# A codebook kernel on one core: twelve groups of GpSimd gathers take new places among the gathers for the down weights

## The chip, the cores and the metric

The kernel runs on one core of one Trainium2 chip. The metric is the device time of one execution in microseconds (us). A profiled execution also gives a trace, from which every row below is taken; its span runs from the first to the last instruction, and L405 is line 405 of the kernel.

## The reference

The input is one sequence of 2048 tokens with 512 features. First comes a small sequence model (input projection, four layers with a convolution written as a damped, rotated scan and a feed-forward part, output projection), added to the input and normalised. Then comes a feed-forward block whose three weight matrices are stored as indices into a codebook of 8192 entries of 8 numbers:

```python
def _dequant(codebook, idx):
    return codebook[idx].reshape(idx.shape[0], -1)
Wg = _dequant(codebook, idx_gate)      # 1376 x 512
Wu = _dequant(codebook, idx_up)        # 1376 x 512
Wd = _dequant(codebook, idx_down)      # 512 x 1376
g = jnp.einsum('bsh,ih->bsi', x, Wg)
u = jnp.einsum('bsh,ih->bsi', x, Wu)
h = jax.nn.silu(g) * u
return jnp.einsum('bsi,hi->bsh', h, Wd)
```

Its result is added to the input of the block and normalised. All of it is float32, and the kernel keeps that precision by splitting each operand into a high and a low part and multiplying three of the four combinations.

## The kernel before, in words

The inner dimension of 1376 is cut into 11 tiles, ten of 128 rows and one of 96. Tile k has two **units**: unit 2k is its gate half, unit 2k+1 its up half. A loop over k = 0 to 9 multiplies the tokens by the weights of tile k (`hidden`) and meanwhile makes the weights of tile k+1.

Weights are made from indices in two ways.

- **On the engines, by quads.** A quad is four columns of codebook entries for 128 rows. SyncE (SP) broadcasts the quad's indices to all partitions (`spread_parts`, L303), VectorE compares them with a counter into a one-hot matrix (`one_hots`, L1067, 4 instructions), TensorE multiplies that by the codebook (`candidates`, 8 matmuls), VectorE picks the right one of 16 candidates (`choose`, L1085), and after every fourth quad TensorE adds the picks up in a bank (`add_up`). A quad thus passes SP, VectorE, TensorE, VectorE and back to SP, whose next broadcast waits for `chosen_made` of five quads earlier. There are 304 quads.
- **By gathers of GpSimd (POOL).** Each indirect DMA fetches 128 entries of 32 bytes. A gather for a unit of gate or up weights (`gather_up`, L394) is a **group** of 16 such DMAs, and spares that unit a quarter of its quads. Twelve units have one (`POOLED`: units 0, 1, 3, 5, 7, 9, 10, 11, 13, 15, 17, 19). The down weights of tile k come wholly by gathers (`gather_down`, L405), in four parts of 16 DMAs each (12 in the last tile). All in all GpSimd issues 192 DMAs for groups and 688 for down rows.

GpSimd works through one list in order, so a DMA whose wait isn't over holds back all behind it. The list is written by `UP_AFTER` (L51): group n stands ahead of down part `UP_AFTER[n]`, where part 4k+q is part q of tile k.

```python
for part in range(TILES * KT + 1):
    for n, after in enumerate(UP_AFTER):
        if after == part:
            gather_up(n)
    if part < TILES * KT:
        gather_down(part // KT, part % KT)
```

Two waits hold this list back. A group has two buffers to go to (`UPS`), so group n waits until TensorE has turned group n-2 into its bank (`turn_up`, then the semaphore `summed`). The down rows have three buffers (`RING`), so the first part of tile k waits until TensorE has turned tile k-3 (`turn_down`, L934, semaphore `turned_down`), besides its indices in `idx_down` (`refill` on SP). TensorE in its turn waits for `up_in` before it turns a group and for `down_in` before it turns a tile.

A loop has 28 quads (24 for k = 4). TensorE turns the group of unit 2k+3 near the end of loop k, and the group of unit 10 in the middle of loop 4. In loops with odd k, `down` also multiplies the activations of two tiles by their down weights. The last tile, the last down products and the output follow the loops, without quads.

Of the kernel before, what the change touches and what calls it, by code (L numbers as in the profile page):

```python
# [25 lines left out]
def build(nc, a, out):  # L26
# [21 lines left out]

    BOTH = (0, 5)
    POOLED = sorted([2 * k + 1 for k in range(FULL)] + [2 * k for k in BOTH])  # L50
    UP_AFTER = (0, 0, 4, 7, 13, 17, 20, 24, 25, 26, 30, 33)  # L51

    def place_of(unit):

# [110 lines left out]
    with ctx:  # L165
# [197 lines left out]
        def _(pool):  # L363
# [45 lines left out]
# [3 lines that stand above are left out]
# [1048 lines left out]
```

How the kernel before makes its waits and increments, by code:

```python
            def spread_parts(quad):  # L293
                unit, turn, part = ORDER[quad]
                n, slot = unit // 2, unit % 2 * UNIT + TURNS * part + turn
                nw = width(quad)
                sp.wait_ge(s[f"parts_out{n % 3}"], 32 * (n // 3 + 1))
                if quad >= BCS:
                    sp.wait_ge(s["chosen_made"], quad - BCS + 1)
                whole = parts[n] if n < FULL else parts_rest
                src = whole[slot:slot + 1].rearrange("o m j p -> o (m j p)").to_broadcast([P, 8 * nw])
                sp.dma_start(bc[quad % BCS][:, 0:8 * nw], src).then_inc(s[f"bc_in{quad % BCS}"], 16)
# [1 line left out]
            def parts_out(k):  # L305
                sp.wait_ge(s["parts_kept"], k + 1)
                whole, nw = (parts[k], P) if k < FULL else (parts_rest, REST)
                for m in range(2):
                    sp.dma_start(whole[:, m, :, :], parts_t[k % 3][:, m, 0:nw]).then_inc(s[f"parts_out{k % 3}"], 16)
# [1 line left out]
            def refill(k):  # L311
                columns = JD if k < FULL else REST // CS
                done = k - IRING
                sp.wait_ge(s[f"down_in{done % RING}"], 16 * KT * JD * (done // RING + 1))
                sp.wait_ge(s["index_down_in"], 16 * done + 16)
                place = k % IRING * JD
                sp.dma_start(idx_down[:, :, place:place + columns], idn[:, :, k * JD:k * JD + columns]).then_inc(s["index_down_in"], 16)
# [115 lines left out]
            def keep_parts(k, src):  # L434
                act.wait_ge(s["parts_turned"], k + 1)
                if k >= 3:
```

## Time and profile before

| | |
|---|---|
| time, three runs | 2094.59, 2096.34, 2099.14 us; median 2096.34 us |
| profiled execution | 2097.55 us, its span 2095.8 us |
| mean granted TensorE clock | 0.790 of full speed |
| TensorE busy with matmuls | 1297.6 us, 62% of the span |
| VectorE busy | 995.5 us, 47% |
| GpSimd busy | 873.9 us, 42%: 895 instructions, 880 of them gathers |
| DMA moved | 93.59 MB, 45 GB/s over the span |

The trace is read with these views: the page of the execution with its span in 40 slices of 52 us; the waits (who waited for whom); the instructions of one source line; the timeline (start and length in us, and in brackets the idle time before it and what ended it; "remote" is a release that no instruction of the profile shows, "issue" is idle time without a wait); and the windows, which give for stretches of the span each engine's busy time in us, its number of instructions as (x28), and the granted clock.

### The profile page before, as it was taken

To read this page: it belongs to the slowest core of one execution; us is meant where nothing else is said; L and a number is where in the kernel's file an instruction comes from. 1 tells how busy PE (TensorE), PEld (TensorE's weight loads), DVE (VectorE), ACT (ScalarE), POOL (GpSimd) and SP (SyncE) were. 2 spreads that over 40 slices of the span, in tenths; PEclk is the share of its full clock that TensorE was granted. 3 is DMA by queue.
4 is the path that set the end of the run, shared out by engine and by line. 5 is a ranking of instruction groups with operands and counts; after the bars stand their busy time and mean duration, and the time that the engine had idled before them with its cause. 6 is when DMAs were issued, how large, how long until landed. Compare 5 with 4: busy or idle time off the path is not lost.

```text
span 2095.8 us, 16819 instructions
## 1 busy us (share of the span) xinstructions
PE 1297.6 (62%) x5595; PEld 890.4 (42%) x5595; DVE 995.5 (47%) x2158; ACT 259.6 (12%) x393; POOL 873.9 (42%) x895
## 2 busy tenths in 40 slices
PE   1127998129962883891495783593694122599998
PEld 1014443006641661660374561372472010477886
DVE  0028896117840660760473561371482010478875
ACT  0002787013000000000000000000000000000013
POOL 6730377752077047047205547217217777000000
PEclk6558999559985895895797986696796555699999
DMA  7002111001220111220121221121121010112212
GB/s 146 4 7 48 42 43 25 3 3 42 85 55 9 56 57 14 73 75 5 44 64 40 62 66 16 35 63 24 42 84 31 8 13 8 36 60 92 76 51 81
DMA packets 96972, 93.59 MB, mean 45 GB/s; under 512 B 53549, under 2 KB 57909, under 8 KB 96886
## 3 DMA queue, kind: packets, MB, share of 16 engines
q1 hardware_dynamic: 64692, 83.86, 13.6%
q0 software_dynamic: 28160, 3.66, 3.6%
q10 hardware_dynamic: 4034, 4.98, 0.8%
q8 instruction: 46, 0.75, 0.1%
q14 instruction: 40, 0.33, 0.0%
HBM read 87.53 MB, written 4.90 MB: 44 GB/s over the span
## 4 chain that ended last, share of the span: by engine, by line
PE 44%; another core or an unknown queue 40%; DVE 8%; issue 6%; ACT 1%; DMA 0%; DVEq 0%; SPq 0%; ACTq 0%
PE cand L658 23%; PE bank L658 21%; DVE one_hot L1067 4%; DVE chosen L1085 1%; DVE work L1043 1%; PE cand L838 0%; DVE work L1333 0%; DVE h L1287 0%; DMA work<-in_L_ffn_idx_up 0%; ACT x L510 0%; ACT xt L446 0%; DVE x L1043 0%; ACT x1t_hi L514 0%; DVE prod L1043 0%
## 5 line engine op out<-in xcount | busy, mean ns | idle before, releaser
L658 PE MATMUL cand<-one_hot,book 128*128 128x512 f32 (+1 forms) x2432 | 673.4, 421 | 446.0 <-DVE one_hot L1067 224.8
L1067 DVE TENSOR_SCALAR one_hot<-bc,low_of 128x512 fp32r<-128x512 uint16 (+1 forms) x1216 | 503.1, 476 | 618.8 <-remote 527.3
L405 POOL DMA_INDIRECT stage_down<-in_L_ffn_codebook,idx_down x688 | 670.4, 974 | 260.2 <-issue 209.3
L658 PEld LDWEIGHTS cand<-one_hot,book 128*128 128x128 f32 x2432 | 477.9, 202 | 643.1 <-issue 284.8
L394 POOL DMA_INDIRECT stage_up<-in_L_ffn_codebook,idx_up x192 | 201.4, 1049 | 648.7 <-PE bank L658 586.7
L1085 DVE SCALAR_TENSOR_TENSOR chosen<-bc,high_of,cand 128x512 f32<-128x512 uint16 (+1 forms) x304 | 221.0, 727 | 137.2 <-remote 113.8
L658 PE MATMUL bank<-x1t_hi,w 128*128 128x512 f32 (+1 forms) x704 | 251.8, 413 | 36.0 <-issue 35.9
L658 PEld LDWEIGHTS bank<-x1t_hi,w 128*128 128x128 f32 (+1 forms) x704 | 138.5, 197 | 77.6 <-issue 46.8
L658 PE MATMUL bank<-x1t_lo,w 128*128 128x512 f32 (+1 forms) x352 | 143.2, 407 | 19.6 <-issue 19.6
L658 PE MATMUL bank<-chosen,adder 128*32 128x512 f32 (+1 forms) x608 | 102.5, 604 | 45.4 <-issue 45.4
L603 ACT ACTIVATE prod<-bank 128x512 f32<-128x512 f32 (+1 forms) x44 | 26.3, 599 | 788.4 <-remote 508.3
L610 ACT ACTIVATE act_hi<-prod 128x512 fp32r<-128x512 f32 x40 | 25.3, 633 | 562.7 <-DVE prod L1043 513.8
L658 PE MATMUL bank<-wd,act_hi 128*128 128x512 f32 x272 | 84.5, 392 | 3.1 <-DVE x L1043 3.1
L658 PEld LDWEIGHTS bank<-x1t_lo,w 128*128 128x128 f32 (+1 forms) x352 | 68.9, 196 | 36.5 <-issue 21.5
L1043 DVE TENSOR_TENSOR x<-x,bank 128x512 f32<-128x512 f32 x76 | 51.9, 683 | 51.6 <-PE bank L658 28.8
L838 PE MATMUL cand<-ident,x 128*128 128x128 f32 x64 | 13.8, 354 | 94.2 <-issue 61.7
L658 PEld LDWEIGHTS bank<-wd,act_hi 128*128 128x128 f32 x272 | 50.8, 188 | 15.6 <-DVE x L1043 4.8
L838 PEld LDWEIGHTS cand<-ident,x 128*128 128x128 f32 x64 | 9.1, 176 | 107.1 <-issue 68.5
L658 PE MATMUL bank<-wd,act_lo 128*128 128x512 f32 x136 | 53.2, 391 | 0.0
L658 PEld LDWEIGHTS bank<-chosen,adder 128*32 128x32 f32 x608 | 16.0, 108 | 82.3 <-issue 79.8
L658 PE MATMUL bank<-xt,wint 128*128 128x512 f32 x32 | 16.9, 675 | 50.7 <-DVE cols L1043 48.2
L1043 DVE TENSOR_TENSOR prod<-prod,bank 128x512 f32<-128x512 f32 (+1 forms) x44 | 29.9, 680 | 20.3 <-PE bank L658 20.3
(182 smaller groups left out, 807.6 us busy)
## 6 DMA issues: line engine op xcount, KB each, us to landing
bc<-index_parts SPq DMA_DIRECT2D x272, 256.0 KB
stage_down<-in_L_ffn_codebook,idx_down POOLq DMA_INDIRECT x688
bc<-index_parts_rest SPq DMA_DIRECT2D x32, 192.0 KB
x<-in_L_attn_x ACTq DMA_DIRECT2D x4, 1024.0 KB, 5.9
out_x<-x SPq DMA_DIRECT2D x16, 256.0 KB, 2.0
stage_up<-in_L_ffn_codebook,idx_up POOLq DMA_INDIRECT x192
index_parts<-parts_t SPq DMA_DIRECT2D x20, 32.0 KB, 1.9
w_in<-in_L_attn_W ACTq DMA_DIRECT2D x2, 256.0 KB
```

The costliest lines, as they stand in the source:

```text
L394: pool.indirect_dma_start(stage_up[n % UPS][:, j * CS:(j + 1) * CS], None, a["L0_ffn_codebook"], bass.IndirectOffsetOnAxis(ap=idx_up[:, pl ...
L405: pool.indirect_dma_start(stage_down[k % RING][:, q, j * CS:(j + 1) * CS], None, a["L0_ffn_codebook"], bass.IndirectOffsetOnAxis(ap=idx_do ...
L603: act.activation(prod[0:n, c % 2, :], bank[0][0:n, :], ACT.Silu).then_inc(s["gate_silu"], 1)
L610: act.activation(act_of(k)[0][0:n, c * C:(c + 1) * C], prod[0:n, c % 2, :], ACT.Copy).then_inc(s["act_hi_made"], 1)
L658: return pe.matmul(dst, lhs, rhs, start=start, stop=stop)
L838: done = pe.transpose(turned_x1[tile % 2][:, k * P:(k + 1) * P], x[:, tile, k * P:(k + 1) * P], ident[:, :])
L1043: return v.tensor_tensor(o, x0, x1, op)
L1067: done = v.tensor_scalar(one_hot[quad % 2][:, q, 0:nw], bc[quad % BCS][:, 0:nw], low_of[:, q:q + 1], None, ALU.is_equal)
L1085: v.scalar_tensor_tensor(chosen[quad % CHOSEN][:, 0:nw], bc[quad % BCS][:, nw:2 * nw], high_of[:, 0:1], cand[cand_of(quad)][:, 0:nw], ALU. ...
```

## The change

One line changes. Groups 3 to 11 stand ahead of other down parts; groups 0, 1 and 2, the DMAs themselves, their buffers and their waits stay.

```diff
-    UP_AFTER = (0, 0, 4, 7, 13, 17, 20, 24, 25, 26, 30, 33)
+    UP_AFTER = (0, 0, 4, 8, 12, 16, 20, 22, 24, 28, 32, 36)
```

The instructions of TensorE, VectorE, ScalarE and SyncE stand in the same order as before. On GpSimd three places of the list matter; `stage_up0` and `stage_up1` are the buffers of the groups, `stage_down0` to `stage_down2` those of the down rows, and x16 counts DMAs that stand in a row.

The first place is GpSimd's list from the group of unit 5 (in `stage_up1`) over that of unit 7 (in `stage_up0`) to that of unit 9. Before:

```order
L394 DMA stage_up1<-in_L0_ffn_codebook,idx_up 128x8 x16
L405 DMA stage_down1<-in_L0_ffn_codebook,idx_down 128x8 x16
L405 DMA stage_down2<-in_L0_ffn_codebook,idx_down 128x8 x64
L405 DMA stage_down0<-in_L0_ffn_codebook,idx_down 128x8 x16
L394 DMA stage_up0<-in_L0_ffn_codebook,idx_up 128x8 x16
L405 DMA stage_down0<-in_L0_ffn_codebook,idx_down 128x8 x48
L405 DMA stage_down1<-in_L0_ffn_codebook,idx_down 128x8 x16
L394 DMA stage_up1<-in_L0_ffn_codebook,idx_up 128x8 x16
```

Now:

```order
L394 DMA stage_up1<-in_L0_ffn_codebook,idx_up 128x8 x16
L405 DMA stage_down2<-in_L0_ffn_codebook,idx_down 128x8 x64
L394 DMA stage_up0<-in_L0_ffn_codebook,idx_up 128x8 x16
L405 DMA stage_down0<-in_L0_ffn_codebook,idx_down 128x8 x64
L394 DMA stage_up1<-in_L0_ffn_codebook,idx_up 128x8 x16
```

The last part of tile 1 (16 into `stage_down1`) now precedes the group of unit 5; the first part of tile 3 (16 into `stage_down0`), which stood ahead of the group of unit 7, follows it; the first part of tile 4 (the second 16 into `stage_down1`) now follows the group of unit 9.

The second place is the list from the group of unit 10 over those of units 11 and 13 to that of unit 15 and the down rows behind it. Before:

```order
L394 DMA stage_up0<-in_L0_ffn_codebook,idx_up 128x8 x16
L405 DMA stage_down2<-in_L0_ffn_codebook,idx_down 128x8 x64
L394 DMA stage_up1<-in_L0_ffn_codebook,idx_up 128x8 x16
L405 DMA stage_down0<-in_L0_ffn_codebook,idx_down 128x8 x16
L394 DMA stage_up0<-in_L0_ffn_codebook,idx_up 128x8 x16
L405 DMA stage_down0<-in_L0_ffn_codebook,idx_down 128x8 x16
L394 DMA stage_up1<-in_L0_ffn_codebook,idx_up 128x8 x16
L405 DMA stage_down0<-in_L0_ffn_codebook,idx_down 128x8 x32
L405 DMA stage_down1<-in_L0_ffn_codebook,idx_down 128x8 x32
```

Now:

```order
L394 DMA stage_up0<-in_L0_ffn_codebook,idx_up 128x8 x16
L405 DMA stage_down2<-in_L0_ffn_codebook,idx_down 128x8 x32
L394 DMA stage_up1<-in_L0_ffn_codebook,idx_up 128x8 x16
L405 DMA stage_down2<-in_L0_ffn_codebook,idx_down 128x8 x32
L394 DMA stage_up0<-in_L0_ffn_codebook,idx_up 128x8 x16
L405 DMA stage_down0<-in_L0_ffn_codebook,idx_down 128x8 x64
L394 DMA stage_up1<-in_L0_ffn_codebook,idx_up 128x8 x16
L405 DMA stage_down1<-in_L0_ffn_codebook,idx_down 128x8 x64
```

Half of tile 5 (`stage_down2`) moves behind the group of unit 11, the whole of tile 6 (`stage_down0`) stands behind that of unit 13, and the whole of tile 7 (`stage_down1`) behind that of unit 15.

The third place is the end of the list, from the group of unit 17 (`stage_up0`) over that of unit 19 (`stage_up1`). Before:

```order
L394 DMA stage_up0<-in_L0_ffn_codebook,idx_up 128x8 x16
L405 DMA stage_down1<-in_L0_ffn_codebook,idx_down 128x8 x32
L405 DMA stage_down2<-in_L0_ffn_codebook,idx_down 128x8 x16
L394 DMA stage_up1<-in_L0_ffn_codebook,idx_up 128x8 x16
L405 DMA stage_down2<-in_L0_ffn_codebook,idx_down 128x8 x48
L405 DMA stage_down0<-in_L0_ffn_codebook,idx_down 128x8 x64
L405 DMA stage_down1<-in_L0_ffn_codebook,idx_down 128x8 x48
```

Now:

```order
L394 DMA stage_up0<-in_L0_ffn_codebook,idx_up 128x8 x16
L405 DMA stage_down2<-in_L0_ffn_codebook,idx_down 128x8 x64
L394 DMA stage_up1<-in_L0_ffn_codebook,idx_up 128x8 x16
L405 DMA stage_down0<-in_L0_ffn_codebook,idx_down 128x8 x64
L405 DMA stage_down1<-in_L0_ffn_codebook,idx_down 128x8 x48
```

Behind the last group stand 112 DMAs instead of 160: three parts of tile 8 (48 into `stage_down2`) now precede it.

## Rows read from the trace of the kernel before

**Rows 1.** The page: the span in 40 slices, TensorE, GpSimd, granted clock.

```profile
PE   1127998129962883891495783593694122599998
POOL 6730377752077047047205547217217777000000
PEclk6558999559985895895797986696796555699999
```

**Rows 2.** The waits, whole span: for what GpSimd's gathers wait.

```profile
POOL stage_up L394 <- PE bank L658: 586.7, 9, 108.6
...
POOL stage_down L405 <- PE bank L934: 50.8, 1, 50.8
```

**Rows 3.** The instructions of line 394 (groups): who waited for them (nobody listed).

```profile
who waited for it (us, times):
busy tenths in 40 slices 5000303000030030030002330011011000000000
```

**Rows 4.** The page's costliest groups of instructions: the gathers for down rows.

```profile
L405 POOL DMA_INDIRECT stage_down<-in_L_ffn_codebook,idx_down x688 | 670.4, 974 | 260.2 <-issue 209.3
```

**Rows 5.** Timeline of VectorE within 1592 to 1756 us.

```profile
1624.53 1.85 DVE L1067 TENSOR_SCALAR one_hot<-bc,low_of 128x512 fp32r<-128x512 uint16 x4 [29.87 <-remote]
1660.93 0.75 DVE L1085 SCALAR_TENSOR_TENSOR chosen<-bc,high_of,cand 128x512 f32<-128x512 uint16 x1 [34.55 <-remote]
```

**Rows 6.** Timeline of TensorE within 1597 to 1630 us.

```profile
1602.04 0.58 PE L658 MATMUL bank<-x1t_lo,w 128*128 128x512 f32 x1 [1.52 <-issue]
1604.15 0.59 PE L658 MATMUL bank<-x1t_hi,w 128*128 128x512 f32 x1 [1.53 <-issue]
```

**Rows 7.** The DMA view of 1600 to 1660 us: all that moved.

```profile
DMA packets 1537, 0.21 MB, mean 3 GB/s; under 512 B 1536, under 2 KB 1536, under 8 KB 1536
```

**Rows 8.** Windows from one turned group to the next: units 3, 5, 7, 9, 10, 11, 13, 15, 17, 19.

```profile
core 0: us, PE busy (x) PEld busy (x) DVE busy (x) ACT busy (x) POOL busy (x), PEclk, DMA share, GB/s
574.30:755.20 180.90, 114.97 (x501) 82.78 (x504) 82.89 (x169) 7.35 (x12) 78.74 (x80) 0.80 0.18 44
755.20:907.10 151.90, 98.43 (x420) 68.05 (x419) 72.11 (x153) 5.47 (x10) 61.82 (x64) 0.81 0.19 50
907.10:1094.30 187.20, 112.58 (x502) 82.05 (x501) 82.74 (x168) 7.88 (x13) 77.96 (x80) 0.79 0.17 42
1094.30:1161.30 67.00, 44.36 (x211) 32.13 (x210) 32.49 (x68) 2.33 (x4) 31.60 (x32) 0.82 0.20 49
1161.30:1222.80 61.50, 43.00 (x203) 31.07 (x204) 30.96 (x66) 3.06 (x5) 31.92 (x32) 0.83 0.22 54
1222.80:1403.40 180.60, 120.27 (x503) 85.14 (x502) 82.09 (x167) 7.96 (x13) 79.06 (x80) 0.79 0.18 43
1403.40:1558.10 154.70, 97.94 (x424) 68.45 (x427) 72.47 (x153) 5.54 (x10) 62.11 (x64) 0.80 0.19 50
1558.10:1869.60 311.50, 131.06 (x502) 89.16 (x502) 82.32 (x167) 7.80 (x13) 169.72 (x176) 0.65 0.12 26
1869.60:1955.90 86.30, 85.01 (x424) 62.81 (x427) 71.29 (x153) 5.66 (x10) 0.00 (x0) 1.00 0.27 81
```

**Rows 9.** The same windows, picks of line 1085 alone: the quads of each.

```profile
1094.30:1161.30 67.00, 8.89 (x12) 0.82 0.20 49
...
1869.60:1955.90 86.30, 20.65 (x28) 1.00 0.27 81
```

**Rows 10.** Windows: the lone 16 gathers, 64 in the layers, after the last.

```profile
497.00:574.30 77.30, 71.26 (x315) 50.57 (x313) 61.34 (x132) 4.67 (x8) 15.90 (x16) 0.98 0.29 84
236.90:336.90 100.00, 95.47 (x365) 46.80 (x364) 95.34 (x170) 84.25 (x110) 80.52 (x64) 1.00 0.18 43
...
1783.80:1810.00 26.20, 6.45 (x12) 3.56 (x12) 3.72 (x9) 0.00 (x0) 0.04 (x1) 0.50 0.01 1
```

**Rows 11.** GpSimd's groups of instructions within 236.9 to 336.9 us.

```profile
L405 POOL DMA_INDIRECT stage_down<-in_L_ffn_codebook,idx_down x48 | 59.8, 1246 | 14.6 <-issue 14.6
```

**Rows 12.** Timeline of TensorE about 1244 us: tile 5's down rows turned.

```profile
1243.86 0.60 PE L934 MATMUL bank<-ident,stage_down 128*128 128x128 f32 x4
```

## The prediction, made before the changed kernel ran

> **What bounds the kernel now.** I read the page first. In its 40 slices [rows 1] GpSimd and TensorE are busy in turns: where GpSimd stands at 7, TensorE mostly stands at 2 to 4 and its granted clock falls to 5 or 6 tenths; where GpSimd stands at 0, TensorE stands at 8 or 9 with the clock at 9. GpSimd's gathers are off any chain of results, yet the kernel advances mainly between them.
>
> The waits say who holds whom. GpSimd waits nine times, 586.7 us in all, for TensorE to turn a group, and once 50.8 us for a turned tile of down rows [rows 2]. Nobody is listed as waiting for a group [rows 3]. So the gathers come in time already, and placing them nearer to the dates at which buffers come free shortens no wait of TensorE. What remains is what gathers do to their neighbours.
>
> The timelines show that. Within the long run of gathers after 1582 us VectorE sits 29.87 us before one quad's comparison and 34.55 us before its pick [rows 5]; two matmuls without a producer to wait for start 2.1 us apart though each takes 0.6 us [rows 6]; and from 1600 to 1660 us every data packet moved is a small one of a gather, at 3 GB/s [rows 7]. So the index broadcast isn't in transfer all that time and no bandwidth is short: hand-overs from engine to engine come late while gathers are issued back to back. I call this the stall. A denser issue matters: in 236.9 to 336.9 us, 64 gathers stand beside TensorE busy for 95.47 of 100 us [rows 10]; there VectorE is busy for 95.34 us and a gather takes 1246 ns [rows 11] instead of 974 [rows 4].
>
> The price is read from windows that run from the turn of one group to the turn of the next [rows 8]. Each begins with the release of the next group and holds that burst alone. All have 28 quads, but those from 9 to 10 and from 10 to 11, which have 12 [rows 9]; the odd and the even ones differ in other matmuls, by some 80 of 500. The last, without a gather, takes 86.3 us; with 64 gathers the same stretch takes 151.9 and 154.7 (mean 153.3); with 80, the other kind takes 180.9, 187.2 and 180.6 (mean 182.9), and with 176 it takes 311.5.
>
> **The change part by part.** The computation, the 880 DMAs and the order of every other engine stay. What moves is how many gathers follow each turn. From the lists, before and now: ahead of the turn of 3, a lone 16 and none; 3 to 5, 80 and 80; 5 to 7, 64 and 80; 7 to 9, 80 and 48; 9 to 10, 32 and 48; 10 to 11, 32 and 80; 11 to 13, 80 and 80; 13 to 15, 64 and 80; 15 to 17, 176 and 128. Both add up to 624. The first 256 (groups 0 to 3, down rows 0 to 2) stay one block with another order inside, which I cost at nothing: group 3 comes 16 gathers, some 20 us, later, and isn't turned before 755.2 us [rows 8].
>
> Prices per gather:
> - Between 80 and 176: (311.5 - 182.9) / 96 = 1.34 us.
> - Of 64: (153.3 - 86.3) / 64 = 1.05 us on average.
> - Of 32: 12 quads alone would take 12/28 of 86.3 = 37.0 us, so the two short stretches pay (67.0 + 61.5 - 74.0) / 2 = 27.3 us each, 0.85 us per gather. The second 32 of 64 then cost 67.0 - 27.3 = 39.7 us, or 1.24 each.
> - The lone 16: in its window, 497 to 574.3 us, TensorE lacks 77.3 - 71.3 = 6.0 us at clock 0.98 [rows 10]. I take 6 us; bounds 0 (idle for another reason) and 16 x 1.24 = 20.
>
> So a burst's first gathers are cheap and each later one costs about what its issue takes (0.97 us and some 0.3 us between, 209.3 us over 687 [rows 4]). The change takes 16 gathers from a place where they were cheap and puts them behind others. With 1.24 us up to 80 and 1.34 beyond:
>
> - 5 to 7: 16 more, +19.8 us.
> - 7 to 9: 32 fewer, -39.7.
> - 9 to 10: 16 more, +19.8.
> - 10 to 11: 48 more, +59.5.
> - 13 to 15: 16 more, +19.8.
> - 15 to 17: 48 fewer, -64.3.
> - The lone 16 gone, -6.
>
> The sum is **+8.9 us**. The profiled execution took 2097.55 us, so 2106.4; the median lies 1.2 us lower, so **2105 us**.
>
> Bounds: an arriving gather costs at least 0.85 us (the short bursts) and at most 1.43 (1.28 of issue, and a share of the stall that outlasts the burst: 26.2 us after 176, 0.15 each [rows 10]). For 96 arriving gathers that is 82 to 137 us against my 119. I stay at 1.24, since most of them stand as numbers 33 to 80 of a burst. Equal bursts scatter by 6.6 us (180.6 to 187.2), so six altered ones add about 8 us either way.
>
> What moves past what: tile 5's second half now lands in the stretch 9 to 10, by about 1160 us on the old clock (1094.3, and 48 gathers of 1.28 us), and its turn was at 1243.86 [rows 12]; the other down tiles have a loop or more. SP's refills wait for tiles that still land long before their slot. These cost nothing; without that cover, a late tile would hold TensorE by a part of a burst, up to 60 us.
>
> A rule speaks against the reading. The Trainium skill, SBUF — State Buffer, "SBUF: two separate sides", says that only the port pair shared by VectorE and GpSimd causes contention and that TensorE and ScalarE never wait on anyone. By that rule a burst costs the other engines nothing, and the sum would be 0 instead of 8.9. Its other half agrees with the trace, as gathers beside dense VectorE work take 1246 ns [rows 11]; but rows 6 show TensorE slow beside gathers, so the measurement decides for the price here.
>
> **The rivals.**
>
> *Cheap arrivals, so faster.* The stall may need time to build, counted anew in every burst: then 16 more cost the mean of a short burst, not its margin. With 0.85 us in 9 to 10 (+13.6) and 1.05 in 5 to 7, 13 to 15 (+16.8 each) and 10 to 11 (+50.4), the arrivals cost 97.6 against 110.0 saved: -12.4 us, 2084 us. It decides once an arriving gather costs less than 110.0 / 96 = 1.15 us. For it: the means are lower than the margins. Against it: the second 32 of 64 already cost 1.24, and the third place would be the 33rd to 80th.
>
> *No difference.* Either the stall follows something other than the bursts, or the lone 16 cost their full 20 us, hidden in work that loop 0 lacks. The total of gathers is the same and the time stays at 2096 us. For it: 624 on both sides. Against it: the short idle time in that window. The named rule of the skill leads here too.
>
> *Two bursts fuse, so slower still.* The burst after the turn of unit 10 grows from 32 to 80 gathers, about 100 us, and that after the turn of 11 follows when 12 quads are through. If the stall has no time to drain, the next 80 lose their cheap start, 39.7 - 27.3 = 12.4 us: 2118 us. Against it: most of the 12 quads still have to pass in the clear, as now.
>
> **How the numbers follow.** Forecast 0.50, cheap arrivals 0.18, no difference 0.24, fused bursts 0.08. A change of 0.2%, 4 us, is about what a measurement of this kernel can tell. Faster thus has 0.18, within 0.2% has 0.24, slower has 0.58. The forecast's own range is 2097 to 2114 (8 us of scatter). The range of 2084 to 2120 leaves out half of the cheap arrivals, some of the fused case and the far ends of the price, some 0.2 in all.
>
> **What would show it.** In the profile after, GpSimd is busy for the same 870 us; the window from 10 to 11 takes some 121 us and that from 15 to 17 some 247; 5 to 7 and 13 to 15 some 173, 7 to 9 some 147, 9 to 10 some 87; the idle time ahead of 574 us shrinks. Wrong would be: 10 to 11 under 110 us (cheap arrivals), windows that keep their old lengths although their gathers changed (no link), a long wait of TensorE for down rows, or a stretch 11 to 13 well over 187 us (fused).

## The result, and the profile after

In 13 runs each the changed kernel took 2110.64 us (2104.35 to 2115.11) and the kernel before 2097.18 us (2090.28 to 2108.68). The ratio is 1.0063, its 95% interval 1.0046 to 1.0079: some 13 us slower. Where some executions of a kernel took over 1.5% longer than its fastest, the ratios of this document leave them out. The profiled execution's span is 2107.8 us, 12.0 more than before.

The page of the changed kernel, its span in 40 slices, answers to [rows 1]:

```profile
span 2107.8 us, 16819 instructions
...
PE   2127997129933962793975328169239611699998
...
POOL 6730487740275067035054765712750777100000
PEclk6568999559975985796997758579659855799999
```

TensorE and GpSimd still take turns. What moved is where GpSimd's 7s stand. The windows of the changed kernel run again from turn to turn, units 3, 5, 7, 9, 10, 11, 13, 15, 17, 19, and the last row is loop 0 from its first pick (at 494.5 us) to the turn of unit 3; they answer to [rows 8]:

```profile
core 0: us, PE busy (x) PEld busy (x) DVE busy (x) ACT busy (x) POOL busy (x), PEclk, DMA share, GB/s
563.00:745.10 182.10, 115.12 (x497) 82.41 (x496) 82.73 (x168) 7.36 (x12) 78.47 (x80) 0.79 0.17 43
745.10:919.80 174.70, 102.66 (x420) 70.08 (x419) 72.61 (x153) 5.58 (x10) 77.27 (x80) 0.75 0.18 44
919.80:1065.70 145.90, 112.06 (x502) 82.15 (x501) 82.16 (x168) 7.87 (x13) 47.26 (x48) 0.87 0.20 53
1065.70:1150.00 84.30, 44.84 (x215) 32.13 (x217) 31.90 (x67) 2.32 (x4) 46.45 (x48) 0.78 0.18 40
1150.00:1276.20 126.20, 50.76 (x201) 34.46 (x201) 31.80 (x67) 3.05 (x5) 77.58 (x80) 0.65 0.14 30
1276.20:1459.10 182.90, 111.25 (x503) 82.27 (x502) 81.89 (x167) 7.95 (x13) 78.24 (x80) 0.79 0.17 42
1459.10:1634.40 175.30, 102.15 (x420) 69.45 (x419) 72.30 (x153) 5.60 (x10) 77.14 (x80) 0.75 0.18 44
1634.40:1881.60 247.20, 122.62 (x505) 86.46 (x506) 82.16 (x167) 7.84 (x13) 123.27 (x128) 0.72 0.15 33
1881.60:1967.90 86.30, 85.01 (x424) 62.87 (x427) 71.29 (x153) 5.67 (x10) 0.00 (x0) 1.00 0.27 81
494.50:563.00 68.50, 68.33 (x318) 49.49 (x319) 60.93 (x131) 4.67 (x8) 0.00 (x0) 1.00 0.31 93
```

The same stretch of the kernel before, from its first pick in loop 0, has the lone 16 gathers:

```profile
497.40:574.30 76.90, 70.86 (x313) 50.22 (x311) 60.95 (x131) 4.67 (x8) 15.90 (x16) 0.98 0.30 84
```

Each stretch moved with its number of gathers; where that number stayed, it moved by 2.3 us at most:

| stretch | gathers before, now | forecast us | measured us |
|---|---|---|---|
| loop 0 | 16, 0 | -6 | -8.4 |
| 3 to 5 | 80, 80 | 0 | +1.2 |
| 5 to 7 | 64, 80 | +19.8 | +22.8 |
| 7 to 9 | 80, 48 | -39.7 | -41.3 |
| 9 to 10 | 32, 48 | +19.8 | +17.3 |
| 10 to 11 | 32, 80 | +59.5 | +64.7 |
| 11 to 13 | 80, 80 | 0 | +2.3 |
| 13 to 15 | 64, 80 | +19.8 | +20.6 |
| 15 to 17 | 176, 128 | -64.3 | -64.3 |
| 17 to 19, and the end | 0, 0 | 0 | 0.0 |

With 2.9 us less ahead of loop 0 (494.5 against 497.4, where the order inside the first block changed) the column gives +12.0 us, the difference of the spans. Part of a longer stretch is the clock: between 10 and 11 TensorE was busy for 7.8 us more with the same work, at a granted clock of 0.65 instead of 0.83. VectorE's timeline in the stretch 10 to 11 shows what the added gathers do there; before, the longest wait of that kind in that stretch took 15.89 us:

```profile
1212.02 1.69 DVE L1067 TENSOR_SCALAR one_hot<-bc,low_of 128x512 fp32r<-128x512 uint16 x4 [27.10 <-remote]
1213.63 0.74 DVE L1085 SCALAR_TENSOR_TENSOR chosen<-bc,high_of,cand 128x512 f32<-128x512 uint16 x1
1245.62 1.69 DVE L1067 TENSOR_SCALAR one_hot<-bc,low_of 128x512 fp32r<-128x512 uint16 x4 [31.25 <-remote]
```

GpSimd's work is unchanged (871.9 us busy), and its wait for the groups' buffers grew (586.7 us in [rows 2]), while the 50.8 us that it waited for a turned tile there are gone:

```profile
POOL stage_up L394 <- PE bank L658: 654.6, 9, 110.1
```

### The profile page after: what moved, and what is told of

Read it like the earlier page. It is cut to its first block, busy times and chain, and to the rows that moved or that the text cites. A ratio compares the mean times of both kernels' runs of the same rounds, so it can differ in the third digit from the quotient of the medians.

```text
span 2107.8 us, 16819 instructions
## 1 busy us (share of the span) xinstructions
PE 1290.0 (61%) x5595; PEld 888.9 (42%) x5595; DVE 994.8 (47%) x2158; ACT 259.7 (12%) x393; POOL 871.9 (41%) x895
## 3 DMA queue, kind: packets, MB, share of 16 engines
q0 software_dynamic: 28160, 3.66, 3.5%
## 4 chain that ended last, share of the span: by engine, by line
PE 46%; another core or an unknown queue 33%; issue 13%; DVE 6%; ACT 1%; DMA 0%; DVEq 0%; SPq 0%; ACTq 0%
PE cand L658 24%; PE bank L658 21%; DVE one_hot L1067 3%; DVE chosen L1085 1%; DVE work L1043 1%; PE cand L838 0%; DMA work<-in_L_ffn_idx_up 0%; ACT xt L446 0%; DVE work L1333 0%; DVE h L1287 0%; ACT x L510 0%; DVE x L1043 0%; DVE act_lo L1043 0%; ACT x1t_hi L514 0%
## 5 line engine op out<-in xcount | busy, mean ns | idle before, releaser
L1067 DVE TENSOR_SCALAR one_hot<-bc,low_of 128x512 fp32r<-128x512 uint16 (+1 forms) x1216 | 502.7, 476 | 616.0 <-remote 400.5
L658 PEld LDWEIGHTS bank<-wd,act_hi 128*128 128x128 f32 x272 | 50.8, 188 | 15.5 <-DVE x L1043 4.8
```

Of the source, the lines that this page charges most:

```text
L658: return pe.matmul(dst, lhs, rhs, start=start, stop=stop)
L1067: done = v.tensor_scalar(one_hot[quad % 2][:, q, 0:nw], bc[quad % BCS][:, 0:nw], low_of[:, q:q + 1], None, ALU.is_equal)
```

## The experiments

The theory: gathers issued back to back stall the hand-overs between the other engines; a burst's first gathers are cheap, each later one costs about 1.3 us. Three questions follow. Is it the lone 16 whose place was lost? Does a gather's price hang on its place in a burst, and not on the total? And what makes a burst stall the others? The diffs show only the lines that carry each edit.

### The lone 16 gathers alone

**e1_lone_only**, against the kernel before:

```diff
-    UP_AFTER = (0, 0, 4, 7, 13, 17, 20, 24, 25, 26, 30, 33)
+    UP_AFTER = (0, 0, 4, 7, 12, 17, 20, 24, 25, 26, 30, 33)
```

> The kernel before, with one number of the table altered (13 becomes 12): the lone 16 gathers of tile 3 no longer run by themselves in loop 0 but behind the next group, whose burst grows from 80 to 96; every other burst keeps its length. Theory (a burst's first gathers are cheap, each later one costs about 1.3 us): the stretch up to the turn of unit 3 gets about 8 us shorter, the stretch 3 to 5 about 21 us longer, sum +13 us, nearly all of what the whole change costs. Rival A (each gather costs the same wherever it stands): 0 us, as the total stays. Rival B (the loss comes from the longer bursts after the turns of units 10 and 13, not from the lone 16): 0 us here.

Measured: ratio to the kernel before on the same chip 1.0027 (0.9996 to 1.0058), some 6 us. That holds the rivals' 1.000, and the theory's 1.006 (13 us) lies just past its end, so the time decides for neither. Its traced execution has a span 63.6 us longer than that of the kernel before, and 33.6 us of these lie ahead of loop 0, whose first pick comes at 531.0 us instead of 497.4. The two windows concerned lie behind that, loop 0 and the stretch 3 to 5:

```profile
531.00:599.40 68.40, 68.24 (x317) 49.37 (x319) 60.77 (x131) 4.67 (x8) 0.00 (x0) 1.00 0.32 93
599.40:810.90 211.50, 115.94 (x497) 82.55 (x496) 82.45 (x168) 7.37 (x12) 92.80 (x96) 0.75 0.17 38
```

Loop 0 lost the same 8.5 us as in the changed kernel, and the burst of 96 took 30.6 us more than that of 80 [rows 8], where 21 were expected: together +22.1 us. The direction is the theory's; the size is not settled by this run.

**e2_lone_kept**, against the changed kernel:

```diff
-    UP_AFTER = (0, 0, 4, 8, 12, 16, 20, 22, 24, 28, 32, 36)
+    UP_AFTER = (0, 0, 4, 8, 13, 16, 20, 22, 24, 28, 32, 36)
```

> The changed kernel, with one number put back (12 becomes 13): the lone 16 gathers run by themselves in loop 0 again, and the burst between the turns of units 3 and 5 has 64 instead of 80; all other bursts as in the changed kernel. Theory: 16 fewer late gathers save 20 to 21 us and the lone 16 cost 8 us, so 12 to 13 us faster than the changed kernel and within 3 us of the kernel before (2097 us). Rival A (flat price) and rival B (the longer bursts in the middle are the loss): as slow as the changed kernel, about 2110 us.

Measured: ratio to the kernel before 1.0009 (0.9981 to 1.0038), where the changed kernel had 1.0063 (1.0046 to 1.0079) and both rivals wanted 1.006. The intervals just miss each other, but the kernel before took some 2097 us beside the one and 2122 beside the other, and from chip to chip the ratios of e3 and e7 below differ by 1.0% although their times agree within 0.3%. So the ratio points to the lone 16 and doesn't settle it. Its two windows:

```profile
496.60:574.50 77.90, 71.80 (x314) 51.26 (x312) 61.16 (x131) 4.67 (x8) 15.98 (x16) 0.96 0.32 83
574.50:742.90 168.40, 112.44 (x500) 82.28 (x502) 82.57 (x169) 7.37 (x12) 62.63 (x64) 0.82 0.19 46
```

The lone 16 cost 9.4 us in loop 0, and the 16 that left the burst gave 13.7 us, less than the 20 expected: 0.86 each. By these two windows the lone place saves only 4.3 us, where e1's say 22.1 and the theory 13. The price of one block of 16 behind a burst thus scatters between 13.7 and 30.6 us about its 20. That the lone place is the cheaper one, both runs show; that it is nearly all of the change's loss, they don't.

### A burst cut into portions

**e8_four_lone**, against the kernel before:

```diff
-    UP_AFTER = (0, 0, 4, 7, 13, 17, 20, 24, 25, 26, 30, 33)
+    UP_AFTER = (0, 0, 4, 7, 16, 17, 20, 24, 25, 26, 30, 33)
+            gate = {12 + n: quads_of(0)[slot] for n, slot in enumerate((5, 10, 15, 20))}
+                if part in gate:
+                    pool.wait_ge(s["chosen_made"], gate[part])
```

> The kernel before, with all 64 gathers of tile 3 held back into four portions of 16 in loop 0 (at slots 5, 10, 15, 20), so that the burst from the turn of unit 3 to that of unit 5 falls from 80 to 32 (group and one part of tile 4). Other bursts as before. Theory: 48 late gathers at 1.24 us save 59 us there; the four portions cost what the same four cost in the gated kernel, 120.2 - 76.9 = 43 us more than the lone 16. Sum -16 us, ratio 0.992. Rival (flat price per gather): loop 0 gains what the burst loses, ratio 1.000.

Measured: 2068.76 us, ratio 0.9881 (0.9857 to 0.9906), faster by 25 us where 16 were expected. Loop 0 and the stretch 3 to 5:

```profile
494.40:600.40 106.00, 74.80 (x316) 53.33 (x316) 62.06 (x130) 4.66 (x8) 59.66 (x59) 0.84 0.26 62
600.40:723.10 122.70, 112.78 (x501) 82.02 (x504) 82.55 (x169) 7.37 (x12) 40.28 (x38) 0.93 0.24 63
```

The shortened burst gave 58.2 us (180.9 [rows 8] to 122.7), as expected, but some of that is luck: by their starts in the trace, five of the 64 held back still fell behind the turn of unit 3, so that 37 gathers stand in the burst instead of 32, and each of the 43 that left it gave 1.35 us instead of 1.24. Loop 0 got longer by 29.1 us (76.9 to 106.0) instead of 43. The total of gathers is the same in both kernels, so a flat price is out.

**e4_gated** does that for tiles 3 to 10, against the kernel before:

```diff
-    UP_AFTER = (0, 0, 4, 7, 13, 17, 20, 24, 25, 26, 30, 33)
+    UP_AFTER = (0, 0, 4, 7, 16, 20, 24, 28, 30, 32, 36, 40)
+            gate = {12 + 4 * k + n: quads_of(k)[slot] for k in range(8) for n, slot in enumerate((5, 10, 15, 20))}
```

> The kernel before, with down rows 3 to 10 cut into portions of 16 gathers, each held back until a given quad of the loop is picked (slots 5, 10, 15, 20 of a loop), and each group at the turn that frees its buffer: 40 bursts of 16 instead of 9 long ones. Theory (the first 16 of a burst cost 6 to 8 us): 40 times 8 is 320 us where the bursts now cost some 610, so about 1800 us. Rival A (flat price per gather, 1.0 to 1.3 us): unchanged within 1%, 2080 to 2110 us. Rival B (the stall doesn't drain between portions): as rival A or slower.

Measured: 1849.25 us, ratio 0.8709 (0.8642 to 0.8775), 49 us above the 1800 of the theory and far below both rivals. The stretches 3 to 5 and 5 to 7:

```profile
619.10:758.40 139.30, 111.45 (x498) 80.75 (x498) 82.65 (x169) 7.24 (x12) 81.92 (x80) 0.92 0.26 57
758.40:883.30 124.90, 93.65 (x424) 66.46 (x426) 72.56 (x151) 5.63 (x10) 75.66 (x73) 0.90 0.27 61
```

80 gathers in portions cost 41.6 us less than in one burst (180.9). A likely reason for the rest of the price, which no run tests, is that portions 5 quads apart, some 15 us (5/28 of 86.3), are closer than the 20 us that 16 gathers take.

### The distance between gathers

**e3_paced**, against the changed kernel, puts work on GpSimd behind each gather, from the third group and the second down tile on:

```diff
+        pace = sb("pace", [P, 256])
+            def slow_down():
+                if paced[0]:
+                    pool.wait_ge(s["paced"], paced[0])
+                pool.memset(pace[:, :], 0.0).then_inc(s["paced"], 1)
+                paced[0] += 1
```

> The changed kernel, with a memset of a scratch tile (128x256) on GpSimd behind each gather from the second group and the second down tile on, so that gathers start some 1.6 to 1.8 us apart instead of 1.25. Theory (the stall comes from gathers issued too densely, a backlog that grows while they come faster than they are worked off): no long waits of VectorE any more, each loop takes about as long as its 80 gathers (130 to 145 us instead of 180), total 1750 to 1850 us. Rival (each gather holds the others for a fixed time, whatever its distance): bursts last 30 to 45% longer and so does the stall, some 200 us slower, 2300 us.

Measured: **1506.62 us**, ratio 0.7095 (0.7045 to 0.7146), far below the 1750 expected. The page, GpSimd's groups, and waits of VectorE and TensorE:

```profile
span 1504.3 us, 17603 instructions
...
PE   2011869997899999999999979969927998999828
...
POOL 6773006888897988898888888888888888888860
PEclk7555979998699999999999999989977998999959
...
L417 POOL DMA_INDIRECT stage_down<-in_L_ffn_codebook,idx_down x688 | 674.0, 980 | 121.3 <-issue 121.3
...
L394 POOL MEMSET pace<- 128x256 f32 x784 | 319.7, 408 | 0.4
```

```profile
DVE one_hot L1081 <- remote: 3.1, 3, 1.5
PE bank L948 <- DMA stage_down<-in_L_ffn_codebook,idx_down: 96.1, 5, 36.8
```

TensorE and GpSimd are now busy at the same time. The waits of VectorE's comparisons for a release that no instruction shows fell to 3.1 us, from 400.5 in the changed kernel and 527.3 in the kernel before. TensorE waits for down rows instead, 96.1 us in all. A gather (980 ns), its memset (408) and the idle time (121.3 us over 688, 0.18) make a distance of 1.57 us. The forecast was too high because it let each loop last as long as its 80 gathers. The stretch 3 to 5 shows otherwise:

```profile
486.10:590.60 104.50, 103.37 (x499) 77.35 (x499) 93.45 (x169) 7.36 (x12) 91.17 (x131) 1.00 0.34 75
```

Of GpSimd's 131 instructions there, 66 are gathers: its list no longer keeps step with the loops but runs on through the last ones, which had no gathers before.

**e5_pace128, e9_pace192 and e6_pace64** take the same kernel with narrower memsets (e9 with the table of before):

> As the paced kernel (1506.6 us), with a memset half as wide (128x128), so that gathers start about 1.4 us apart instead of 1.54. The stall outlasted the bursts of the kernel before by 11 to 15% of their length, which puts the rate at which gathers are worked off near one in 1.40 to 1.43 us. Theory (a backlog, which grows only while gathers come faster than that): about at the edge, 1400 to 1520 us, with at most short waits of VectorE left. Rival (any gap between gathers lets the others through): GpSimd remains the bound, 784 gathers each 0.12 us cheaper, 1410 us and no waits.

> The paced kernel with the table of before (1501.6 us, memset 256 wide, gathers 1.54 us apart), with the memset 192 wide, gathers about 1.47 us apart. With 1.40 us some stretches ran free (88 us for 28 quads) and others stalled (165 us). Theory (backlog, worked off at one gather in about 1.40 to 1.43 us): no stall any more at 1.47, GpSimd still the bound and 784 gathers each 0.06 us cheaper, 1450 to 1470 us. Rival (the edge lies higher, or the stall is a chance event that gets rarer with distance): some stretches stall, 1520 to 1800 us.

> As the paced kernel, with a memset a quarter as wide (128x64), gathers about 1.33 us apart. Theory (backlog): the gathers come faster than they are worked off, the stall returns, 1600 to 2050 us, and VectorE waits of over 10 us stand in the trace again. Rival (any gap lets the others through): 1360 to 1400 us.

| memset | distance, worked out as for e3 | time | comparisons' waits <-remote |
|---|---|---|---|
| 256 | 1.57 us | 1506.62 us | 3.1 us |
| 192 | 0.974 + 0.344 + 0.18 = 1.50 us | 1593.06 and 1621.13 us | 54.2 us |
| 128 | 0.970 + 0.262 + 0.18 = 1.41 us | 1854.32 and 1886.09 us | 224.3 us |
| 64 | 0.965 + 0.184 + 0.16 = 1.31 us | 2125.66 us, ratio 1.0141 (1.0109 to 1.0172) | 444.1 us |
| none (the changed kernel) | 0.975 + 0.30 = 1.28 us | 2110.64 us | 400.5 us |

The sums are means; the median distance of two starts, over the last 530 gathers of each trace, is 1.45, 1.39, 1.34, 1.28 and 1.25 us in the order of the rows. With 64 GpSimd also waits 46.7 us in all for the semaphore of the memset before (at most 0.4 with 256), so some gathers stand further apart than the sum says.

With 128 two neighbouring stretches of 28 quads, 5 to 7 and 7 to 9, behave each in its own way (in e3 they took 88.1 and 105.7 us):

```profile
690.10:777.80 87.70, 86.10 (x420) 63.00 (x420) 77.17 (x151) 5.62 (x10) 75.49 (x117) 1.00 0.36 87
777.80:942.90 165.10, 118.48 (x502) 85.38 (x501) 84.78 (x169) 7.83 (x13) 84.66 (x140) 0.84 0.20 47
```

That may be more than chance: 13 to 15, of the same kind as 5 to 7 (some 420 matmuls), took 90.3 us, and 3 to 5, 11 to 13 and 15 to 17, of the other kind (some 500), took 139.0, 148.5 and 280.5. But of the two stretches of 12 quads one took 41.5 us and the other 154.5. What parts them stays open.

A memset behind each gather is no cure by itself (e6): the rival "any gap lets the others through" is out, though e6 also lies above the theory's 1600 to 2050. The distance decides, with its edge between 1.41 and 1.57 us. The backlog theory put the edge at 1.40 to 1.43 and expected 1400 to 1520 us of e5 and 1450 to 1470 of e9; both missed, and e9's rival (the edge lies higher, 1520 to 1800) came true. At 1.50 us comparisons wait up to 3.7 us each and picks up to 10.2. Of the 91 us by which e9's traced execution is longer than that of e7 (below: 256 wide, the same table), 68 lie ahead of the turn of unit 3 (at 547.8 us instead of 480.0). So the edge is softer or higher than the theory had said.

**e10_half_entries** asks what is piling up:

```diff
-                    pool.indirect_dma_start(stage_down[k % RING][:, q, j * CS:(j + 1) * CS], None, a["L0_ffn_codebook"],
-                                            bass.IndirectOffsetOnAxis(ap=idx_down[:, q, column:column + 1], axis=0)
+                    pool.indirect_dma_start(stage_down[k % RING][0:64, q, j * CS:(j + 1) * CS], None, a["L0_ffn_codebook"],
+                                            bass.IndirectOffsetOnAxis(ap=idx_down[0:64, q, column:column + 1], axis=0)
```

> The changed kernel (2110 us) with gathers that fetch 64 entries instead of 128 each; the other 64 rows of each gathered block are zeroed once at the start, so half of the gathered weights are left out of the product. The number of gathers, their order and waits stay. Theory A (the backlog counts entries: descriptors that the DMA side works off): half as much per gather, no stall although they are issued as densely, 1350 to 1600 us. Theory B (it counts gathers: their completions or the issue itself): the stall stays, over 2000 us, or longer still if GpSimd issues such a gather faster.

The gathers for groups change in the same way. Measured: 2171.05 us in one execution, beside 2123.44 us for the kernel before on that chip. GpSimd's gathers, its DMA queue here and in the kernel before, and the stretch 3 to 5:

```profile
L405 POOL DMA_INDIRECT stage_down<-in_L_ffn_codebook,idx_down x688 | 633.8, 921 | 209.9 <-issue 209.9
```

```profile
q0 software_dynamic: 28160, 1.86, 2.3%
q0 software_dynamic: 28160, 3.66, 3.6%
```

```profile
586.80:781.20 194.40, 113.91 (x497) 82.19 (x496) 82.45 (x168) 7.35 (x12) 73.85 (x80) 0.77 0.15 40
```

Half the entries leave the stall as long, or longer, while GpSimd issues a gather 5% faster. So it doesn't count the entries or bytes moved. It may count packets: the bytes halved, but each gather still moves 32 packets (28160 for 880 gathers), 16 of data and 16 of 4 bytes. What is worked off per gather (its packets, its completion signals, or something in the issue) no run tells apart; that stays open.

A pile of the gathers' own transfers isn't it. In the kernel before, from 500 us on and with packets and gathers paired in order, a gather's last data packet starts 1.83 us (median) after the gather does among numbers 129 to 176 of the longest burst, 1.88 us among numbers 17 to 32 of all bursts, and 3.36 us at most; its last packet of 4 bytes ends 3.38 us after that start at most. "Backlog" thus names how the stall behaves (it needs density, and outlasts the burst); a queue that fills no run has shown.

### Does the table matter without the stall?

**e7_paced_old_order** is e3 with the table of the kernel before; **e11_ten_groups** is e7 without two groups (the table loses its last two entries too):

```diff
-    POOLED = sorted([2 * k + 1 for k in range(FULL)] + [2 * k for k in BOTH])
+    POOLED = sorted([2 * k + 1 for k in range(FULL - 2)] + [2 * k for k in BOTH])
```

> The paced kernel (256-wide memset) with the table of the kernel before. Theory (the change costs only by how many gathers stand in a row, and that price is gone): within 1.5% of the paced kernel with the new table, 1485 to 1530 us. Rival (the placing itself matters: with the old table GpSimd sits longer behind groups whose buffer isn't free, or TensorE waits for late down rows): differs by over 2%, more likely slower, as GpSimd now bounds the kernel and the old table lets it idle.

> The paced kernel with the table of before (1501.6 us), without the groups of units 17 and 19: 32 gathers fewer, 8 quads more. GpSimd is the bound there, and TensorE waits for the down rows of the last tiles. Theory (GpSimd's list, 1.54 us per gather, sets the end): 49 us less for GpSimd, up to 24 us more of quads that partly hide: 1460 to 1480 us. Rival (the quads set the end in the last loops): 1500 to 1525 us.

Measured: e7 1501.55 us, ratio 0.7163 (0.7149 to 0.7178), where e3 had 0.7095 on another chip: 0.3% apart by the medians, 1.0% by the ratios, and of opposite sign. Once gathers are paced, no difference between the tables is established. e11 took **1464.74 us**, ratio 0.6896 (0.6876 to 0.6916), the fastest kernel of the study, within the 1460 to 1480 of its theory. Its chain that ended last is still mostly GpSimd's:

```profile
POOL 55%; PE 22%; another core or an unknown queue 9%; issue 8%; DVE 5%; ACT 1%; DMA 1%; DVEq 0%; SPq 0%; POOLq 0%; ACTq 0%
```

## Why the prediction came out as it did

- **Where the stall was read.** The turns that the prediction saw in [rows 1] hold in most slices and not in all: in eleven of the fourteen slices in which GpSimd stands at 7, TensorE stands at 1 to 4, and in three at 6 to 9. Two of those overlap the window of [rows 11], whose gathers stand at a distance of 1.55 us (1.246 and 0.30 between), about that of the paced kernel.
- **Nobody waits for a group, so a better date gains nothing.** The changed kernel again lists no wait of TensorE for gathered data, and no stretch became shorter than its gathers explain.
- **The price by place in the burst.** The marginal 1.24 us up to 80 and 1.34 beyond held within 5.2 us in all six altered stretches, and to the decimal in the largest saving (-64.3), which is luck, as equal bursts scatter by 6.6 us. That a later gather costs about what its issue takes holds for the dense distance alone: at 1.57 us the stretch 3 to 5 took 104.5 us (e3) instead of 182.1. The largest misses are the 48 gathers added between 10 and 11 (64.7 us, 1.35 each) and the lone 16 (8.4 us, not 6; TensorE was also busy for 2.5 us more there, 70.86 us instead of 68.33, at clock 0.98 instead of 1.00, which counting its idle time left out).
- **The sum.** +8.9 us was forecast; +12.0 stands between the spans and some 13 between the medians. Between the spans, the six altered stretches came to +19.8 instead of +14.9, the lone 16 to -8.4 instead of -6, and the two stretches with an unchanged 80 to +3.5; the part ahead of loop 0 gave back 2.9. The two misses of size, 4.9 and 2.4 us, lie within the scatter of equal bursts that the prediction allowed for. With 125 us arriving, 114 leaving and that scatter, a total this close is partly luck; the sizes of the six stretches carry more.
- **The rivals.** *Cheap arrivals* needed under 1.15 us per arriving gather; 96 arrivals cost 125.4 us, 1.31 each. *No difference* fell with the windows, whose lengths followed their gathers, and with e8; the lone 16 cost 8.4 us there and not their full 20. *Two bursts fuse* did not happen: the stretch 11 to 13 took 182.9 us with 80 gathers, as before.
- **The rule that speaks against the reading.** The Trainium skill, SBUF — State Buffer, "SBUF: two separate sides", limits contention among the engines to the port pair of VectorE and GpSimd. The stall lies outside of it: TensorE is slow too [rows 6], and e3 adds 784 memsets of 408 ns on GpSimd and takes 29% less time than the kernel before, so more work of GpSimd in SBUF does not by itself stall the others. Where the rule does apply, the runs fit it: beside those memsets VectorE's one-hot comparison takes 565 ns on average instead of 476.

## What to carry to other kernels

When an engine that nobody waits for is busy exactly while the others idle, price it by windows that hold the same work and a different number of its instructions; here marginal prices from such windows forecast the move (+8.9 us, measured +12.0) and averages had its sign wrong (-12.4). Before placing small gathers anew, look at their distance: here a pause behind each (1.57 us from one to the next instead of 1.28) was worth some 600 us, and the placing 13. Here 16 lone gathers in a busy stretch cost 8.4 us, and 16 behind a long burst 13.7 to 30.6, so tidying them into the burst costs.

## What the runs showed of the hardware that was not expected

- Indirect gathers of 128 entries of 32 bytes, issued every 1.28 us, hold up hand-overs to VectorE by up to 34.55 us each and TensorE's matmuls too, at a DMA load of 3 GB/s [rows 5 to 7]; every 1.57 us they hold up next to nothing (comparisons wait 3.1 us in all, picks 7.2). At 1.41 us a stretch of 28 quads took either 88 to 90 us or 139 and more.
- The stall doesn't shrink with half the entries per gather, the number of packets staying (e10: 194.4 us for the stretch that took 182.1), and a gather's data land no later at the end of a burst than at its start.
- The granted clock follows: 0.79 of full speed in the mean with the stall, 0.903 paced, 0.918 with ten groups.
